# A bidirectional selective scan on one Trainium2 core: the scan reads its drive from PSUM, the states are added by transposes

## Chip, cores and metric

The kernel runs on one core of one Trainium2 chip. Five engines with instruction streams of their own share an on-chip memory (SBUF) and the accumulator memory (PSUM, eight banks of 512 f32 per partition): TensorE (PE) multiplies matrices, VectorE (DVE), ScalarE (ACT) and GpSimd (POOL) work element by element, SyncE (SP) starts DMA transfers. They meet through semaphores. The metric is the device time of one execution in microseconds; all arithmetic is f32 unless said otherwise, and an f32 matmul is two passes of PE in the trace (a transpose is one).

## The reference

Tokens [128, 128] are embedded to h [128 sequences, 128 steps, 64 features] and go through attentions, expert layers and, as the last layer but one, a bidirectional Mamba block. Only that block is touched. For each of two directions (the second sees the features flipped):

```python
xin, z = split(x @ in_w.T)                 # x = layernorm(h); 128 channels each
xc = silu(causal_conv4(xin) + conv_b)
dt_low, Bm, Cm = split(xc @ xproj_w.T)     # 4, 16, 16 columns
dt = softplus(dt_low @ dt_w.T + dt_b)
A = -exp(A_log)                            # [128 channels, 16 states]
def step(h, (dt_t, B_t, C_t, u_t)):        # over 128 time steps, for 16 states
    h = exp(dt_t * A) * h + dt_t * B_t * u_t
    y = sum over states of h * C_t
y = (y + D * xc) * silu(z)
out = y @ out_w.T
# block: h = h + (fwd(x) + flip(bwd(flip(x))) + x)
```

Here exp(dt·A) is called the decay and dt·B·u the drive of a state.

## The kernel before

A program of stages works on h, which stays in SBUF as [128 time steps, 128 sequences, 64]: column attention, an expert layer, ALiBi attention, another expert layer, periodic attention, a routed MLP, then `mamba`, then the towers. `mamba` starts with two blocks (constants, then the loops of all engines). It takes G = 4 sequences as a tile (512 columns of channels x time), 32 tiles, and for each tile SLOTS = 32 slots: 16 states of the first direction, 16 of the second. `sweep` (L118) runs tiles -1 to 32 on every engine and calls the engine's own `slot(j, n, p)` for each slot j; what stands in those functions, and at which j, is the order of work, written by hand. For tile n the slots scan, add and gate, while the same slots prepare tile n + 1 (f in the code) and normalize tile n + 2 (l).

In a slot, ACT computes the decay with an exponential whose per-partition scale is A (`decay`, L2426) into one of two PSUM buffers `decay_ps`. PE makes the drives of eight states at a time (`fill`, L2567): per 32-row block of time, matmuls of the transposed dt·u (`duT`) with block-diagonal B (`diag`) land in the four banks `drive_ps`, and ACT copies each bank into SBUF (`copy_drive`, L2438). DVE scans (`scan`, L2248) into a ring of RING = 8 states. POOL multiplies a state by its row of C (`weigh`, L2337), which SP broadcasts to all partitions by DMA (`read`, L2158, 1 MB for four states, two buffers), out of the rows that it wrote to DRAM (`write`, L2151). LAG = 4 slots later PE adds the state into `y_ps` by a matmul with the identity (`add_state`, L2577). When the 16 states of a direction are added, DVE forms y + D·u (`mix`, L2231), POOL gates it, PE projects it (`project_out`) and DVE adds it to h.

All other PE results of a tile pass through one bank, `ring_ps`, one after the other: the turned norm, the convolutions (L2494), the low projections, dt, B, z, the turned dt·u (L2536), the output. The softplus is put together from ACT's absolute value, exponential and logarithm (`logarithms`, L2413, which needs another function table than the rest, so a table load before and after it), DVE's `clipped` (L2212) and `round_off` (L2218), and POOL's four steps (L2307 to L2323). DVE builds `diag` from `ring_ps` and an eye (`diagonal`, L2224). The norm of tile n + 2 is spread over DVE, ACT and POOL slots.

## Time and profile before

| | us |
|---|---|
| median of three runs | 4911.02 (4908.84 to 4918.0) |
| the profiled execution | 4892.69 |
| its span, first to last instruction | 4891.0 |
| set-up block of the scan stage | 2363.4 to 2373.9 |
| first tile's preparation | 2373.9 to 2424.4 |
| from the first scan to the end of the last | 2424.4 to 4486.4, 2062.0 |

In the profile, busy time is the time in which an engine executed an instruction; "idle before" is the time for which it stood before one, put down to the instruction that released it. Times are microseconds from the span's start. The granted clock of PE is given as a share of its 2.4 GHz; its lower level, 1.2 GHz, is .50.

### The profile page before, as it was taken

The numbers are of one execution on the slowest core, as the hardware profiler recorded it, in microseconds if no ns is written. First come the engines' busy times: TensorE is split into PE (matmuls) and PEld (weight loads), VectorE is DVE, ScalarE is ACT, GpSimd is POOL, SyncE is SP. The second block draws the span as 40 slices with busy tenths as digits, with TensorE's granted clock in tenths as the row PEclk, the third lists the DMA queues.
The fourth block names the chain that finished last, engine by engine and source line by source line (L and its number), as shares of the span: only waits on it lengthen the run. The fifth ranks groups of instructions, "written<-read, shape, count | busy, mean of one in ns | idle before, by whom it ended". The sixth has DMA issues, their size and how long they took to land. (4 is left out here: it accounts for less than half of the span.)

```text
span 4891.0 us, 81756 instructions
## 1 busy us (share of the span) xinstructions
PE 4080.1 (83%) x27034; PEld 1924.3 (39%) x27034; DVE 3312.2 (68%) x4287; ACT 2874.9 (59%) x4538; POOL 2539.4 (52%) x2197
## 2 busy tenths in 40 slices
PE   5898888788887799788698888888888888897797
PEld 3466222344444222356333333333333333333232
DVE  3434666577776677565488888888888888887332
ACT  2332555466666344335477777777777777775354
POOL 7511000255555111235388888888888888887100
PEclk9998999899999899889799999999999999998899
DMA  3000000000000000000033333333333333332001
GB/s 79 15 1 10 22 0 0 5 2 2 2 2 2 1 0 0 0 0 0 27 135 128 128 130 130 136 132 130 130 130 121 130 131 138 130 130 104 0 0 35
DMA packets 79229, 293.22 MB, mean 60 GB/s; under 512 B 37386, under 2 KB 41876, under 8 KB 46100
## 3 DMA queue, kind: packets, MB, share of 16 engines
q1 hardware_dynamic: 74900, 286.16, 16.1%
q0 software_dynamic: 4096, 4.20, 0.4%
q8 instruction: 116, 1.90, 0.2%
q14 instruction: 117, 0.96, 0.1%
HBM read 284.04 MB, written 6.29 MB: 59 GB/s over the span
## 5 line engine op out<-in xcount | busy, mean ns | idle before, releaser
L2337 POOL TENSOR_TENSOR G_state<-G_state,G_c_wide 128x512 f32<-128x512 f32 x1024 | 1294.3, 1281 | 372.8 <-DVE G_state L2248 364.8
L2248 DVE TENSOR_TENSOR_SCAN G_state<-G_decay_ps,G_drive 128x512 f32<-128x512 f32 x1024 | 1200.3, 1206 | 140.5 <-ACT G_decay_ps L2426 139.8
L2577 PE MATMUL G_y_ps<-G_state,ident 128*128 128x512 f32 x2048 | 1088.6, 638 | 17.7 <-DVE G_mixed L2231 17.2
L2438 ACT COPY G_drive<-G_drive_ps 128x512 f32<-128x512 f32 x1024 | 597.9, 584 | 185.7 <-PE G_drive_ps L2567 103.5
L2577 PEld LDWEIGHTS G_y_ps<-G_state,ident 128*128 128x128 f32 x2048 | 344.7, 194 | 452.8 <-issue 336.7
L2567 PE MATMUL G_drive_ps<-G_diag,G_duT 32*128 32x256 f32 x4096 | 321.8, 432 | 173.9 <-ACT G_drive L2438 173.0
L2426 ACT ACTIVATE G_decay_ps<-G_dt,G_af 128x508 f32<-128x508 f32 x512 | 351.6, 687 | 115.7 <-DVE G_state L2248 89.1
L2426 ACT ACTIVATE G_decay_ps<-G_dt,G_ab 128x508 f32<-128x508 f32 x512 | 354.3, 692 | 71.9 <-DVE G_state L2248 71.9
L2567 PEld LDWEIGHTS G_drive_ps<-G_diag,G_duT 32*128 32x128 f32 x4096 | 199.1, 198 | 387.0 <-ACT G_drive L2438 370.7
L1226 POOL TENSOR_TENSOR C_e<-C_e 128x512 f32<-128x512 f32 x128 | 162.6, 1270 | 262.9 <-ACT C_e L1286 262.9
L869 DVE TENSOR_TENSOR L0m_hid<-L0m_hid,L0m_cw_ps 128x1024 f32<-128x1024 f32 x128 | 156.1, 1220 | 134.4 <-PE L0m_cw_ps L1008 106.2
L1292 ACT COPY C_eT<-C_eT_ps 128x512 f32<-128x512 f32 x256 | 150.9, 589 | 151.5 <-PE C_eT_ps L1365 151.5
L949 ACT ACTIVATE L1m_hid<-L1m_hid_ps,L_ffn_b 128x1024 f32<-128x1024 f32 x128 | 142.7, 1115 | 160.1 <-PE L1m_hid_ps L986 160.0
L1365 PE MATMUL C_eT_ps<-ident,C_e 128*128 128x128 f32 x1024 | 167.0, 286 | 74.5 <-ACT C_eT L1292 74.5
L949 ACT ACTIVATE L0m_hid<-L0m_hid_ps,L_ffn_b 128x1024 f32<-128x1024 f32 x128 | 142.6, 1114 | 143.8 <-PE L0m_hid_ps L986 143.4
L869 DVE TENSOR_TENSOR L1m_hid<-L1m_hid,L1m_cw_ps 128x1024 f32<-128x1024 f32 x128 | 156.2, 1220 | 102.8 <-PE L1m_cw_ps L1008 95.6
L902 POOL TENSOR_TENSOR L0m_rstd<-L0m_var,neg_half 128x8 f32<-128x8 f32 x16 | 26.2, 1637 | 367.7 <-DVE L0m_var L793 367.7
L2856 DVE TENSOR_TENSOR H_two<-H_two,H_w_pair 128x1024 f32<-128x1024 f32 x64 | 78.4, 1225 | 193.5 <-ACT H_two L2885 193.5
L1156 DVE TENSOR_REDUCE C_top<-C_s_ps 128x8 f32<-128x1024 f32 x128 | 156.2, 1220 | 59.2 <-PE C_s_ps L1354 59.2
L1160 DVE TENSOR_TENSOR C_e<-C_s_ps,C_top 128x1024 f32<-128x1024 f32 x128 | 156.7, 1224 | 22.6 <-DVE C_top L1156 18.1
L1365 PEld LDWEIGHTS C_eT_ps<-ident,C_e 128*128 128x128 f32 x1024 | 107.4, 141 | 146.3 <-ACT C_eT L1292 100.9
L902 POOL TENSOR_TENSOR L1m_rstd<-L1m_var,neg_half 128x8 f32<-128x8 f32 x16 | 26.2, 1637 | 251.7 <-DVE L1m_var L791 251.7
(437 smaller groups left out, 8061.5 us busy)
## 6 DMA issues: line engine op xcount, KB each, us to landing
G_c_wide<-G_c_rows SPq DMA_DIRECT2D x256, 1024.0 KB, 4.6
h<-in_positions_dram SPq DMA_DIRECT2D x1, 4096.0 KB, 12.6
out_dram<-h SPq DMA_DIRECT2D x1, 4096.0 KB, 20.7
As_rows<-in_L_tok_W_dram,A_ids POOLq DMA_INDIRECT x128, 2.4
G_c_rows<-G_low SPq DMA_DIRECT2D x64, 32.0 KB, 4.4
L_ffn_w<-in_L_ffn_W_dram SPq DMA_DIRECT2D x6, 256.0 KB
C_alibi<-in_alibi_dram SPq DMA_DIRECT2D x1, 464.0 KB, 3.1
H_w<-in_L_ffn_W_dram SPq DMA_DIRECT2D x2, 128.0 KB
```

The lines of the kernel that those rows point to most:

```text
L869: nc.vector.tensor_tensor(hid[:, e % 4, :, :], hid[:, e % 4, :, :], cw_ps[:, :, :], ALU.mult).then_inc(gated, 1)
L949: nc.scalar.activation(hid[:, e % 4, :, :], hid_ps[:, e % 2, :, :], ACT.Gelu, bias=b1[:, e:e + 1]).then_inc(hid_ready, 1)
L1156: nc.vector.tensor_reduce(top[:, r, :, :], s_ps[:, :, r, :, :], X, ALU.max).then_inc(top_ready, 1)
L1160: nc.vector.tensor_tensor(e[:, q % 2, r, :, :, :], s_ps[:, :, r, :, :], bc(top[:, r, :, :], T), ALU.subtract).then_inc(shifted, 1)
L1226: nc.gpsimd.tensor_tensor(e64[:, :, :, :], e[:, q % 2, r, :, :, 0:64], e[:, q % 2, r, :, :, 64:128], ALU.add).then_inc(e64_ready, 1)
L1365: ins = nc.tensor.transpose(eT_ps[:, j, :], e[:, q % 2, r, j, u, :], ident[:, :])
L2248: nc.vector.tensor_tensor_scan(state[:, slot % RING, :], decay_ps[:, slot % 2, :, :].rearrange("p g t -> p (g t)"), drive[:, slot // HALF ...
L2337: nc.gpsimd.tensor_tensor(here, here, c_wide[:, slot // QUAD % 2, slot % QUAD, :], ALU.mult).then_inc(weighted, 1)
L2426: nc.scalar.activation(decay_ps[:, slot % 2, :, 1:], dt[:, k * (1 + p), :].rearrange("p (g t) -> p g t", g=G)[:, :, 1:], ACT.Exp, scale=S[ ...
L2438: nc.scalar.copy(dst, src).then_inc(drive_copied, 1)
L2567: ins = nc.tensor.matmul(drive_ps[:, b, (g % 2) * HALF * BLK:(g % 2 + 1) * HALF * BLK], duT[rows, k, g, :], diag[rows, k, g, side * HALF:( ...
L2577: nc.tensor.matmul(y_ps[:, :], ident[:, :], state[:, slot % RING, :], start=(s == 0), stop=(s == NST - 1)).then_inc(summed, 1)
```

## The change

The drives are scanned where PE puts them. `drive_ps` becomes one bank per sequence; a bank holds 128 steps of four states, interleaved, so that a state's drive is a view with a stride of four elements over all four banks. `fill` runs once per quad of four slots, with matmuls of 128 columns, block by block, the four sequences (32 rows each) next to each other; it waits until the quad before has been scanned. `copy_drive` is gone. The decays go to eight buffers in SBUF, the ring holds 16 states, and the additions follow at least LAG = 6 slots behind by a table `due` (five in a quad in quads 2 to 5, three in the others). A state is added by four transposes into `y_ps[:, k]`, one bank per direction, now with time on the partitions; u·D is put there first by a matmul with a diagonal matrix (`skip_input`), so that `mix` falls away. DVE gates (`gate`), PE turns the result back (`turn_gated`), ACT copies it (`copy_gated`), and one `project_out` a tile accumulates both directions.

There are two ring banks, `ring0` and `ring1`, and two tanh buffers. The norm of all tiles stands in a function `scan_norm` ahead of the stage (eight chunks of 16 sequences; the result goes to DRAM, and SP fetches a tile at a time). The block diagonals are made by DMA: `lay` writes B into a zeroed DRAM array (4096 rows of 64 bytes a tile), `spread_blocks` reads it back as 1 MB per direction. The C rows are written by four DMAs a direction in place of one. The bias of dt is an extra row of its matmul. POOL has six steps a tile beside its weighs. The memsets of the set-up grow by `state`, the larger decays (4096 elements in place of 1024) and rows of `low`. Weights are loaded in one more group.

```diff
@@ mamba, constants
-    RING = 8
-    LAG = 4
+    RING = 16
+    DEEP = 8
+    QUADS = SLOTS // QUAD
+    LAG = 6
+    per_slot = [n for q in range(QUADS) for n in ((1, 1, 1, 2) if q in (2, 3, 4, 5) else (0, 1, 1, 1))]
+    due = [list(range(sum(per_slot[:j]), sum(per_slot[:j + 1]))) for j in range(SLOTS)]
...
-        drive_ps, decay_ps = ps("drive_ps", [P, P // BLK, COLS]), ps("decay_ps", [P, 2, G, T])
-        y_ps, ring_ps = ps("y_ps", [P, COLS]), ps("ring_ps", [P, COLS])
+        decays = sb("decays", [P, DEEP, G, T])
+        drive_ps, y_ps = ps("drive_ps", [P, BLKS, COLS]), ps("y_ps", [P, 2, COLS])
+        ring0, ring1 = ps("ring0", [P, COLS]), ps("ring1", [P, COLS])
@@ SP
                for n in range(TILES):
+                    more = n + 1 < TILES
+                    read(n, 0, 0)
+                    read(n, 0, 1)
+                    write(n, 1)
+                    if n + 2 < TILES:
+                        fetch(n + 2)
+                    read(n, 0, 2)
+                    read(n, 0, 3)
+                    read(n, 1, 0)
+                    read(n, 1, 1)
+                    if more:
+                        write(n + 1, 0)
+                        lay(n + 1)
+                    read(n, 1, 2)
+                    if more:
+                        spread_blocks(n + 1, 0)
+                    read(n, 1, 3)
+                    if more:
+                        spread_blocks(n + 1, 1)
@@ DVE
                def scan(slot, n):
                    m = n * SLOTS + slot
-                    if slot % HALF == 0:
-                        dve.wait_ge(drive_copied, m + HALF)
+                    if slot % QUAD == 0:
+                        dve.wait_ge(filled, n * QUADS + slot // QUAD + 1)
                    dve.wait_ge(decay_ready, m + 1)
                    wait_reuse(dve, summed, m - RING + 1)
-                    nc.vector.tensor_tensor_scan(state[:, slot % RING, :], decay_ps[:, slot % 2, :, :].rearrange("p g t -> p (g t)"),
-                                                 drive[:, slot // HALF % 2, slot % HALF, :, :, :].rearrange("p g b t -> p (g b t)"),
+                    fed = drive_ps[:, :, :].rearrange("p g (t s) -> p (g t) s", s=QUAD)[:, :, slot % QUAD]
+                    nc.vector.tensor_tensor_scan(state[:, slot % RING, :], decays[:, slot % DEEP, :, :].rearrange("p g t -> p (g t)"), fed,
                                                 0.0, ALU.mult, ALU.add).then_inc(scanned, 1)
@@ ACT
                def decay(slot, n, p):
-                    wait_reuse(act, scanned, m - 1)
+                    wait_reuse(act, scanned, n * SLOTS + slot - DEEP + 1)
@@ PE
+                def project_z(k, n, p, more):
+                    if more:
+                        pe.wait_ge(clip_ready, (n + 1) * 2 + k + 1)
...
+                def fill(quad, n):
+                    k, part = quad // (QUADS // 2), quad % (QUADS // 2)
+                    if part == 0:
+                        pe.wait_ge(duT_ready, n * 2 + k + 1)
+                        pe.wait_ge(diag_in[k], 16 * G * (n + 1))
+                    wait_reuse(pe, scanned, n * SLOTS + quad * QUAD)
+                    for b in range(BLKS):
+                        for g in range(G):
+                            rows = slice(g * BLK, (g + 1) * BLK)
+                            ins = nc.tensor.matmul(drive_ps[:, g, b * P:(b + 1) * P].rearrange("p (j s) -> p j s", s=QUAD), duT[rows, k, b, :],
+                                                   diag[rows, k, b, :, part * QUAD:(part + 1) * QUAD], start=True, stop=True)
                    ins.then_inc(filled, 1)
...
                def add_state(slot, n):
-                    nc.tensor.matmul(y_ps[:, :], ident[:, :], state[:, slot % RING, :], start=(s == 0), stop=(s == NST - 1)).then_inc(summed, 1)
+                    for g in range(G):
+                        ins = nc.tensor.matmul(y_ps[:, k, g * P:(g + 1) * P], state[:, slot % RING, g * P:(g + 1) * P], ident[:, :], start=False,
+                                               stop=(s == NST - 1 and g == G - 1), is_transpose=True)
+                    ins.then_inc(summed, 1)
```

On PE, in the middle of a tile of the loop, the kernel before has this (L2577 an addition, L2567 half of a fill of eight states, the others steps of the next tile):

```order
L2577 MATMUL G_y_ps<-G_state,ident 128x512 x2
L2515 MATMUL G_ring_ps<-G_xprojf,G_u 128x16 x4
L2577 MATMUL G_y_ps<-G_state,ident 128x512
L2567 MATMUL G_drive_ps<-G_diag,G_duT 128x256 x8
L2577 MATMUL G_y_ps<-G_state,ident 128x512
L2525 MATMUL G_ring_ps<-G_xp,G_inf 128x512
L2577 MATMUL G_y_ps<-G_state,ident 128x512 x3
L2567 MATMUL G_drive_ps<-G_diag,G_duT 128x256 x8
```

The changed kernel has this on PE from the first projection of z (slot 10) to the fill of the sixth quad (slot 20); L2646 is an addition (four transposes each), L2630 a whole quad's fill, L2581 z, L2565 B turned, L2537 the norm turned:

```order
L2581 MATMUL G_ring0<-G_inf,G_xp 128x128 x4
L2646 MATMUL G_y_ps<-ident,G_state 128x128 x12
L2630 MATMUL G_drive_ps<-G_diag,G_duT 128x128 x16
L2646 MATMUL G_y_ps<-ident,G_state 128x128 x4
L2581 MATMUL G_ring1<-G_inb,G_xp 128x128 x4
L2646 MATMUL G_y_ps<-ident,G_state 128x128 x16
L2630 MATMUL G_drive_ps<-G_diag,G_duT 128x128 x16
L2646 MATMUL G_y_ps<-ident,G_state 128x128 x4
L2565 MATMUL G_ring0<-ident,G_low 128x32 x8
L2537 MATMUL G_ring1<-ident,G_xn 128x128 x2
L2646 MATMUL G_y_ps<-ident,G_state 128x128 x16
L2630 MATMUL G_drive_ps<-G_diag,G_duT 128x128 x16
```

A whole fill now stands before each quad, and the second projection of z stands behind the fill of the fourth.

On DVE the kernel before mixes other steps among single scans; the scan is printed as SCALAR_TENSOR_TENSOR (L2248). Slots 11 to 17:

```order
L2212 TENSOR_SCALAR G_positive<-G_ring_ps,G_dt_bf 128x512
L2248 SCALAR_TENSOR_TENSOR G_state<-G_decay_ps,G_drive 128x512 x2
L2212 TENSOR_SCALAR G_positive<-G_ring_ps,G_dt_bb 128x512
L2248 SCALAR_TENSOR_TENSOR G_state<-G_decay_ps,G_drive 128x512
L2218 TENSOR_SCALAR G_rounded<-G_mag 128x512
L2248 SCALAR_TENSOR_TENSOR G_state<-G_decay_ps,G_drive 128x512 x2
L2224 TENSOR_TENSOR G_diag<-G_ring_ps,G_eye 128x2048
```

The changed kernel, slots 0 to 23 (L2353 is the scan, L2312 silu of u, L2325 and L2331 the softplus, L2338 the gate, L2318 silu of z):

```order
L2312 SCALAR_TENSOR_TENSOR G_u<-G_th,G_ring0 128x512
L2353 SCALAR_TENSOR_TENSOR G_state<-G_decays,G_drive_ps 128x512 x4
L2312 SCALAR_TENSOR_TENSOR G_u<-G_th,G_ring1 128x512
L2353 SCALAR_TENSOR_TENSOR G_state<-G_decays,G_drive_ps 128x512 x4
L2325 SCALAR_TENSOR_TENSOR G_clip<-G_ring0,G_mag 128x512
L2331 TENSOR_SCALAR G_rounded<-G_mag 128x512
L2353 SCALAR_TENSOR_TENSOR G_state<-G_decays,G_drive_ps 128x512 x4
L2325 SCALAR_TENSOR_TENSOR G_clip<-G_ring1,G_mag 128x512
L2331 TENSOR_SCALAR G_rounded<-G_mag 128x512
L2338 TENSOR_TENSOR G_gated<-G_y_ps,G_zg 128x512
L2353 SCALAR_TENSOR_TENSOR G_state<-G_decays,G_drive_ps 128x512 x4
L2318 SCALAR_TENSOR_TENSOR G_zg<-G_th,G_ring0 128x512
```

The other steps now stand between quads of scans, not between single scans.

On ACT, the stretch around the logarithms (slots 13 to 15) of the kernel before:

```order
L2403 ACTIVATE G_mag<-G_ring_ps,G_dt_bb 128x512
L2407 ACTIVATE G_mag<-G_mag 128x512
L2426 ACTIVATE G_decay_ps<-G_dt,G_af 128x4x127
L2438 COPY G_drive<-G_drive_ps 128x2x8x32
L2413 ACT_TABLE_LOAD
L2413 ACTIVATE G_ln<-G_mag 128x512 x2
L2426 ACT_TABLE_LOAD
L2426 ACTIVATE G_decay_ps<-G_dt,G_af 128x4x127
```

and of the changed kernel (L2488 a decay, L2443 tanh of z, L2469 the logarithms, L2454 the copy of the turned B):

```order
L2488 ACTIVATE G_decays<-G_dt,G_af 128x4x127
L2443 ACTIVATE G_th<-G_ring0 128x512
L2488 ACTIVATE G_decays<-G_dt,G_af 128x4x127 x3
L2443 ACTIVATE G_th<-G_ring1 128x512
L2469 ACT_TABLE_LOAD
L2469 ACTIVATE G_mag<-G_mag 128x512 x2
L2488 ACT_TABLE_LOAD
L2488 ACTIVATE G_decays<-G_dt,G_af 128x4x127
L2488 ACTIVATE G_decays<-G_dt,G_ab 128x4x127 x3
L2454 COPY G_bt<-G_ring0 128x128
```

Both tanh of z have moved ahead of the logarithms, and the last decay of the first direction stands behind both table loads.

## Rows read from the trace of the kernel before

**Rows 1.** The page's head: the span.
```profile
span 4891.0 us, 81756 instructions
```
**Rows 2.** Stretches: length, busy of PE PEld DVE ACT POOL, clock, DMA, GB/s.
```profile
2373.90:2424.40 50.50, 30.16 (x97) 13.55 (x97) 14.35 (x23) 18.23 (x34) 12.16 (x10) 0.53 0.11 43
2424.40:4486.40 2062.00, 1811.38 (x8083) 789.49 (x8081) 1705.70 (x1640) 1546.60 (x2687) 1699.71 (x1363) 0.96 0.35 131
```
**Rows 3.** Waits, 2500 to 4300: waiting <- releaser: total, times, longest.
```profile
DVE G_mixed L2231 <- PE G_y_ps L2577: 59.6, 56, 1.4
...
DVE G_positive L2212 <- ACT G_mag L2403: 38.4, 56, 1.0
```
**Rows 4.** Groups, 2500 to 4300: busy, mean ns | idle before, releaser.
```profile
L2248 DVE TENSOR_TENSOR_SCAN G_state<-G_decay_ps,G_drive 128x512 f32<-128x512 f32 x885 | 1038.5, 1206 | 115.8 <-ACT G_decay_ps L2426 115.4
...
L2206 DVE SCALAR_TENSOR_TENSOR G_zg<-G_th,G_ring_ps 128x512 f32<-128x512 f32 x55 | 37.8, 687 | 73.0 <-ACT G_th L2392 73.0
...
L2218 DVE TENSOR_SCALAR G_rounded<-G_mag 128x512 f32<-128x512 f32 x56 | 28.0, 499 | 0.0
...
L2337 POOL TENSOR_TENSOR G_state<-G_state,G_c_wide 128x512 f32<-128x512 f32 x883 | 1117.6, 1282 | 317.2 <-DVE G_state L2248 309.9
...
L2426 ACT ACTIVATE G_decay_ps<-G_dt,G_af 128x508 f32<-128x508 f32 x442 | 303.4, 686 | 106.0 <-DVE G_state L2248 79.6 <-issue 24.9
L2375 ACT COPY G_xp<-G_ring_ps 64x256 f32<-64x256 f32 x108 | 39.7, 368 | 0.9
...
L2413 ACT ACTIVATE G_ln<-G_mag 128x512 f32<-128x512 f32 x56 | 32.2, 621 | 0.3
```
**Rows 5.** The timeline, 2974 to 2980 and 3003 to 3013: start, length.
```profile
2974.61 1.28 ACT L2413 ACT_TABLE_LOAD   x1
...
2979.09 1.22 DVE L2248 TENSOR_TENSOR_SCAN G_state<-G_decay_ps,G_drive 128x512 f32<-128x512 f32 x1 [2.88 <-ACT G_decay_ps L2426]
...
3003.19 3.44 DVE L2248 TENSOR_TENSOR_SCAN G_state<-G_decay_ps,G_drive 128x512 f32<-128x512 f32 x3
...
3004.64 1.25 POOL L2323 TENSOR_TENSOR G_du<-G_dt,G_u 128x512 f32<-128x512 f32 x1
...
3005.95 0.66 PE L2536 MATMUL G_ring_ps<-ident,G_du 128*128 128x128 f32 x4 [1.64 <-POOL G_du L2323]
...
3009.57 0.74 PEld L2567 LDWEIGHTS G_drive_ps<-G_diag,G_duT 32*128 32x128 f32 x16 [0.99 <-ACT G_drive L2438]
3009.57 1.15 PE L2567 MATMUL G_drive_ps<-G_diag,G_duT 32*128 32x256 f32 x16 [0.16 <-ACT G_drive L2438]
...
3012.02 1.99 PE L2494 MATMUL G_ring_ps<-G_xp,G_conv 128*128 128x512 f32 x4
```
**Rows 6.** The clock: a fill after a lull of PE, and transposes of another stage.
```profile
2979.70:2983.10 3.40, 3.40 (x18) 1.67 (x18) 3.40 (x3) 1.72 (x4) 2.51 (x2) 0.50 0.21 39
...
2979.62 2.08 PE L2567 MATMUL G_drive_ps<-G_diag,G_duT 32*128 32x256 f32 x16 [3.92 <-ACT G_drive L2438]
...
450.40:453.80 3.40, 3.40 (x16) 3.40 (x17) 0.50 0.00 0
453.90:460.70 6.80, 6.80 (x49) 6.80 (x48) 1.00 0.00 0
```
**Rows 7.** Two copies of DVE out of PSUM, strided and contiguous: min/median/max.
```profile
L639 DVE COPY h<-Ax_ps x8: 690/692/692, 452.4 to 461.0; 128x512 f32<-128x512 f32 x8
...
L468 DVE COPY Av_v<-Av_ring_ps x32: 690/692/693, 247.9 to 428.4; 128x512 f32<-128x512 f32 x32
```
**Rows 8.** A norm of 16 sequences in the towers, and a memset.
```profile
4510.13 2.90 POOL L2713 TENSOR_TENSOR H_rstd<-H_var,H_half 128x16 f32<-128x16 f32 x1 [5.06 <-DVE H_var L2694]
...
4513.06 1.23 DVE L2698 TENSOR_TENSOR H_xn_all<-H_xc,H_rstd 128x1024 f32<-128x1024 f32 x1 [3.01 <-POOL H_rstd L2713]
...
2364.64 0.91 DVE L2107 MEMSET G_decay_ps<- 128x1024 f32 x1 [0.21 <-issue]
```
**Rows 9.** The page's DMA issues: times, KB each, from issue to landing.
```profile
G_c_wide<-G_c_rows SPq DMA_DIRECT2D x256, 1024.0 KB, 4.6
```

More of the change, by code:

```diff
@@ L2015 @@
 BLK = 32
+BLKS = P // BLK
 HALF = NST // 2
 QUAD = 4
+LOW = 2 * NST + RANK
 def constants_G(c):
-    c["block_eye"] = np.tile(np.eye(BLK, dtype=np.float32), (P // BLK, 1))
+    pass
 def loads_G(nc, S, A, sb, load, zeroed):
-    load(sb("G_eye", [P, BLK])[:, :], A["block_eye"][:, :])
     for k, c in enumerate(DIRS):
@@ L2085, in mamba @@
-        diag = sb("diag", [P, 2, G, NST, BLK])
-        drive = sb("drive", [P, 2, HALF, G, P // BLK, BLK])
+        low = sb("low", [LOW + 1, 2, BLKS, G, BLK])
+        mag, clip = sb("mag", [P, 2, COLS]), sb("clip", [P, 2, COLS])
+        rounded = sb("rounded", [P, 2, COLS])
+        dt, duT = sb("dt", [P, 3, COLS]), sb("duT", [P, 2, BLKS, P])
+        bt = sb("bt", [P, 2, BLKS, NST])
+        diag = sb("diag", [P, 2, BLKS, BLK, NST])
         state = sb("state", [P, RING, COLS])
         c_wide = sb("c_wide", [P, 2, QUAD, COLS])
-        mixed = sb("mixed", [P, COLS])
+        gated, mixed = sb("gated", [P, COLS]), sb("mixed", [P, 2, COLS])
@@ L2105, in _ @@
             def _(dve):
+                nc.vector.memset(state[:], 0.0).then_inc(zeros_set, 1)
+                nc.vector.memset(decays[:], 0.0)
                 nc.vector.memset(xp[:], 0.0)
-                nc.vector.memset(decay_ps[:], 0.0)
                 nc.vector.memset(ones[:], 1.0)
+                nc.vector.memset(low[2 * NST:, :, :, :, :], 1.0)
                 for k, c in enumerate(DIRS):
@@ L2137, in _ @@
             def _(sp):
+                sp.wait_ge(zeros_set, 1)
+                for k in range(2):
+                    whole = blocks[k].rearrange("b g w -> (b g w)").rearrange("(p w) -> p w", p=P)
+                    sp.dma_start(whole, state[:, :, :].rearrange("p s c -> p (s c)")[:, 0:G * BLKS * BLK * (BLK + 1) * NST // P]).then_inc(rows_in, 16)
                 sp.wait_ge(setup_a, 12)
@@ L2287, in slot @@
+                    if exists(n - 1):
+                        if j == 12:
+                            gate(1, n - 1)
+                        if j == 28:
+                            add_out(n - 1)
+                    if exists(n):
                         if j == 16:
-                            diagonal(0, f)
-                        if j == 23:
-                            diagonal(1, f)
-                    if exists(n):
+                            silu_z(0, n)
+                            silu_z(1, n)
+                        if j == 24:
+                            gate(0, n)
@@ L2400, in magnitude, with copy_bt, exponential @@
+                def copy_bt(n):
+                    act.wait_ge(bt_ps, n + 1)
+                    wait_reuse(act, blocks_written, 16 * G * n)
+                    nc.scalar.copy(bt[:, :, :, :].rearrange("p k b s -> p (k b) s"), ring0[:, 0:4 * BLKS * NST].rearrange("p (a c s) -> p a c s", c=2, s=NST)[:, :, 1, :]).then_inc(bt_ready, 1)
+                def exponential(k, n):
                     kk = n * 2 + k
                     act.wait_ge(dt_ps, kk + 1)
-                    wait_reuse(act, dt_chain, (kk - 1) * 2 - 1)
@@ L2528, in turn_du @@
+                def turn_du(k, n, more):
                     pe.wait_ge(du_ready, n * 2 + k + 1)
                     if k == 0:
[L2530 to L2536 removed]
+                        pe.wait_ge(bt_ready, n + 1)
+                    else:
+                        if more:
+                            pe.wait_ge(xp_ready, n + 2)
+                        wait_reuse(pe, h_done, n - 1)
+                    for b in range(BLKS):
+                        ins = nc.tensor.transpose((ring1 if k else ring0)[:, b * P:(b + 1) * P], clip[:, k, b * P:(b + 1) * P], ident[:, :])
@@ L2612, in slot @@
+                    if exists(n) and j == 25:
+                        turn_gated(0, n, exists(f))
+                    if exists(l) and j == 28:
+                        convolve(0, l, p)
+                    if exists(f) and j == 29:
+                        turn_du(1, f, exists(l))
+                    for a in due[j]:
+                        tile, back = (n, a - LAG) if a >= LAG else (n - 1, a - LAG + SLOTS)
                         if exists(tile):
-                            fill(half, pair, tile)
@@ L3007, in _ @@
         def _(sp):
-            sp.wait_ge(loaded, count)
+            for loaded, count in started:
+                sp.wait_ge(loaded, count)
 def build(nc, A, out):
```

609 lines of the change are left out of this document (296 added, 313 removed).

## Prediction

> **What bounds the kernel now.** I read the page's head first, then the stretches, then the waits, then single rows. The profiled execution took 4892.7 us with a span of 4891.0 [rows 1]; the median of the runs is 4911.0, so every sum below is made against 4892.7 and multiplied by 4911.0 / 4892.7 = 1.0037 at the end. The scan stage runs from the first scan to the last in 2062.0 us for 32 tiles, 64.4 us a tile, behind a first-tile part of 50.5 [rows 2]. In the 2062.0 no engine is full: TensorE (PE) is busy 1811.4, or 56.6 a tile, GpSimd (POOL) 53.1, VectorE (DVE) 53.3, ScalarE (ACT) 48.3. So the reader has to look for waits that pass from engine to engine. In the 1800 us from 2500 to 4300, about 27.7 tiles, DVE waits 115.4 for decays and 73.0 for zg's tanh [rows 4], 59.6 for a finished y and 38.4 for the magnitude [rows 3]; POOL waits 309.9 for scans [rows 4]. The largest of DVE's has a face: at 2974.61 ACT loads a function table (1.28), takes two logarithms, loads the other table, and the scan at 2979.09 starts 2.88 late [rows 5]; only two decays fit into PSUM ahead of it. The stage is a ring of small waits around engines that are 75 to 88% busy.
>
> **What goes.** The 32 copies of the drive a tile leave ACT, and with them the reason why ACT is nearly as busy as the rest; it falls to some 35 a tile. DVE loses two diagonals, the norm and the mixing, and gets two gates. It then holds 32 scans of 1.206 = 38.6 and eleven others of .35 to .69 (6.9): 45.5 a tile. POOL keeps 32 weighs of 1.282 [rows 4] and six steps of some 1.3 (1.25 at 3004.64 [rows 5]): 48.8. PE: an addition is now two passes over 512 columns; four such passes take 1.99 with the drain of the last in a convolution [rows 5], so a pass is some .43, an addition .86, 27.5 a tile. Four transposes move 512 columns once: .43 to .44, if they stream like a pass; 49 transposes in a row take 6.80 [rows 6], so .56 at most: 14.1 to 17.9 a tile. What PE holds beside additions and fills (8 x 1.15 = 9.2 [rows 5]) is 19.9 of the 56.6 now, partly at the lower clock; by passes at .43 for 512 columns the same steps are 13.7 afterwards (two convolutions 4.1, the projections 6.8, the small transposes 2.8). With 1.7 for the skip matmuls PE comes to 38.7 a tile, at most 49.
>
> **The new path.** The drive lies in four banks, once: the fill of a quad waits for the fourth scan of the quad before, and the first scan of the next quad waits for the fill. DVE and PE take turns there, eight times a tile. Three scans in a row take 3.44 and the spacing is so (3.44 - 1.206) / 2 = 1.115 [rows 5], so four with the last one's end take 3 x 1.115 + 1.206 = 4.55. The fill now takes 16 passes of 256 columns in 1.15 [rows 5]; afterwards 32 passes of 128, as many columns. I take 1.15; the bound above is 1.8, if each of the eight rounds is held by its weight loads (16 loads span .74 and overlap two deep now [rows 5]), which would add .65 x 8 = 5.2 a tile. The hand-off between engines is .06 (POOL ends at 3005.89, PE starts at 3005.95 [rows 5]), twice .1 with rounding up. So 8 x (4.55 + 1.25) = **46.4**. DVE's other work stands mostly at the quads' heads, where it hides in the 1.25: the two silu_u, the first clip with its rounding. The head of the fourth quad has clip, rounding and gate (.69 + .50 + .69 = 1.88 [rows 4]), .6 too long, that of the fifth two silu_z, .1 too long: **47.1**.
>
> **Late decays.** ACT may run seven slots ahead, but its order sends it into waits for PE, which stands behind the fills. The order now has tanh of the second z, table, two logarithms, table, and only then the last decay of the first direction. That z can be projected only after the second clip, in the same gap. I count from the last scan before the fourth quad: fill to 1.2, an addition to 1.65, z, behind its wait, to 2.7 with its drain, tanh .6, like a logarithm, to 3.3, table 1.28 to 4.55, two logarithms 1.24 to 5.8, table to 7.1, decay .69 to 7.75 [rows 4, 5]. The fourth scan of that quad would want it at about 5.3: **2.5** late. In the same manner the decay behind the second exponential is some .9 late, the one behind copy_bt and the four spreads (4 x .37 [rows 4]) .7, the one behind the second convolution's turn .95. Together **5.0**; the table pair itself remains as it was, so none of this is below zero. In the sixth quad PE itself is too full (five additions, both transposed parts), some .6.
>
> **The clock.** Now, while PE idles behind the table pair (3.92 us), the granted clock falls to .50 for the next 3.4 us [rows 6], that is 1.2 instead of 2.4 GHz; the fill there takes 2.08 instead of 1.15. Afterwards a PE lull of that kind is likely once or twice a tile; each doubles a fill and what follows: I put **3** a tile, bounds 0 and 7.5 (all eight fills at the lower level). Sum: 47.1 + 5.0 + .6 + 3 = **55.7 a tile**, 32 x 55.7 = 1782, 280 less than 2062. The scan's operands change places: decay from SBUF, drive from PSUM with a stride of four elements. A DVE copy that reads PSUM 512 bytes apart takes 692 ns, the contiguous one 692 [rows 7]; I put the stride at nothing.
>
> Transposes alone bring the clock up and hold it: line 633 has .50 in 450.4 to 453.8 and 1.00 from 453.9 to 460.7 [rows 6]. The Trainium skill, page "TensorE: Matmul & The Clock Gate", section "Part 4: PE-mode transpose", says that full clock does not engage in transpose mode, as it does not count as PE-busy in the same way. By that rule the additions would leave the clock low; by the row they keep it up. I go with the row, which is the same kernel's own.
>
> **Serial parts.** The norm moves ahead of the stage: eight chunks of 16 sequences, each bound by POOL: a power of 2.90 [rows 8] and an addition of 1024 elements, 2 x 1.28, 5.45 together, 43.6 in all; a head of five DVE or ACT steps of some 1.2 [rows 8] and a tail of scaling, addition and store, some 13: **+57**, bounds 45 and 70. Set-up: 1024 elements are zeroed in .91 [rows 8], so state (8192) costs 7.3, decays 3072 more 2.7, low .9: **+11**; if SBUF is written faster, 4. The first tile loses its norm and gains the write of the blocks: 50.5 to some 35, **-15**, bounds -25 and +5. Together +53. 4892.7 - 280 + 53 = 4666, times 1.0037 = 4683; to the nearest ten, and a little up for the unevenness of the last tiles, **4690**.
>
> **Rivals.**
> *Nothing is late (faster).* With eight decays ahead ACT could be early enough, and PE without lulls. Then POOL is the bound, 48.8 and a little, 49.5 a tile: 4892.7 + 53 - (2062 - 1584) = 4468, times 1.0037 = 4484. For it: ACT has 20 us a tile less to do. Against it: the order itself puts the logarithms behind a PE projection behind a fill. Chance .17.
> *The transfers bind.* Eight 1 MB reads of C a tile take 4.6 each from issue to landing [rows 9], and a buffer that has come free is needed again one quad later, 8 us now and 7 afterwards, so 2.4 are left over. The change puts two 1 MB block reads a tile and 4096 rows of 64 bytes into the same queue ahead of such reads. If either holds a C read up by some 4.5, POOL stands still for 2.1 twice a tile, some 60 a tile: 4892.7 + 53 - (2062 - 1920) = 4804, times 1.0037 = 4822. Chance .14.
> *The clock stays down (slower).* PE in short bursts between waits is granted .50 in the first-tile part (.53 over 50.5 us at 60% busy [rows 2]). If that is the steady state, PE's least 38.7 becomes 77.4 a tile and is the bound: 2477 for the stage, 4892.7 + 53 + 415 = 5361, times 1.0037 = 5380. The kernel turns slower when a tile costs over 64.4 - 53 / 32 = 62.7, 7.0 more than forecast: PE's work at the lower clock for about six tenths of the stage. For it: each quad has a wait of PE on four scans. Against it: additions run on behind POOL meanwhile, and the clock is .96 over the stage now. Chance .09. A strided scan that costs .22 us more would reach the same point (32 x .216 = 6.9); against it [rows 7]. Chance .04. By the rule of the Trainium skill on transposes the time would be this rival's, 5380.
> *The change does not remove the wait for drives:* it changes it from ACT's copies to PE's fill; that is in the forecast as the 1.25.
>
> **How the numbers follow.** Forecast (52 to 59 a tile, 4565 to 4790) .56, faster rival .17, transfers .14, slower .13. Eight in ten: from below the POOL bound, 4465, to 61 a tile, 4860; the slower cases stay outside with a few hundredths at either end. A difference of .2% is about what a measurement of this kernel can tell from none. Faster .84, within .2% .03, slower .13.
>
> **What will show it.** Scans in groups of four with 1.25 of waiting for the fill between, DVE's chief wait naming drive_ps with some 10 us a tile; a second wait on decays, some 5 a tile, in the third, fourth, fifth and last quad of a tile; granted clock above .85; POOL's wait on scans down from 309.9 to under 150; a stretch of some 57 ahead of the stage. Wrong would be: fills of over 1.8 or a clock near .5 throughout, scans longer than 1.25, or POOL waiting for c_wide.

## The result and the profile after

The changed kernel takes 4873.48 us (median of four runs, 4869.5 to 4874.2) where the kernel before takes 4909.93 on the same chip: a ratio of 0.9924, interval 0.9907 to 0.9942. It is faster, by 36 us; 220 were forecast, and the time lies above the range's end at 4860. The links of the forecast's chain can be found in the trace one by one, but a term was missing from its sum.

The page's head and its two queues that carry instructions and not data, for the changed kernel (packets, MB, share of the DMA engines' time):

```profile
span 4871.4 us, 94527 instructions
...
q8 instruction: 256, 4.19, 0.4%
q14 instruction: 55, 0.45, 0.0%
```

The same stretches as in [rows 2] (length, busy time of PE, PEld, which is PE's weight loads, DVE, ACT, POOL, granted clock, DMA share, GB/s). The first is everything from the end of the stage before to the first scan, the second the scans up to the start of the last one:

```profile
2366.00:2484.00 118.00, 20.81 (x76) 8.00 (x76) 71.26 (x78) 22.77 (x36) 55.66 (x22) 0.55 0.22 72
...
2484.00:4466.20 1982.20, 1542.99 (x15150) 1180.35 (x15151) 1393.77 (x1367) 1048.53 (x1734) 1502.50 (x1208) 0.85 0.56 174
```

The last scan ends at 4467.4, so the scans take 1983.4 us, 79 less than the 2062.0 before; the first scan starts at 2484.0 instead of 2424.4, 60 later. ACT has lost 16 us a tile, PE 8, and PE has nearly twice the matmul passes (15150 for 8083).

The waits from 2500 to 4300 (waiting <- releaser: total, times, longest), against [rows 3, 4]:

```profile
POOL G_state L2407 <- DVE G_state L2353: 403.1, 236, 10.0
...
DVE G_state L2353 <- PE G_drive_ps L2630: 314.6, 163, 9.8
...
DVE G_state L2353 <- ACT G_decays L2488: 214.8, 128, 3.3
...
PE G_drive_ps L2630 <- issue: 109.4, 26, 5.9
...
POOL G_state L2407 <- DMA G_c_wide<-G_c_rows: 35.5, 20, 3.4
```

Before its scans DVE now waits for two things only: the fill, as forecast, but up to 9.8 us at a time where 1.25 was forecast for each; and late decays. The fourth line is the new thing: PE stands before a fill for "issue", that is for nothing that the trace shows, 26 times, twice in each of 13 rounds of the loop, up to 5.9 us.

The groups that answer to [rows 4], and the two of PE (busy, mean ns of one | idle before, releaser):

```profile
L2407 POOL TENSOR_TENSOR G_state<-G_state,G_c_wide 128x512 f32<-128x512 f32 x919 | 1151.2, 1276 | 438.5 <-DVE G_state L2353 403.1 <-DMA G_c_wide<-G_c_rows 35.5
L2353 DVE TENSOR_TENSOR_SCAN G_state<-G_decays,G_drive_ps 128x512 f32<-128x512 f32 x917 | 1056.0, 1203 | 529.5 <-PE G_drive_ps L2630 314.6 <-ACT G_decays L2488 214.8
L2646 PE MATMUL G_y_ps<-ident,G_state 128*128 128x128 f32 x3672 | 552.7, 298 | 0.0
...
L2630 PE MATMUL G_drive_ps<-G_diag,G_duT 32*128 32x128 f32 x7328 | 327.4, 319 | 401.1 <-DVE G_state L2353 291.7 <-issue 109.4
...
L2331 DVE TENSOR_SCALAR G_rounded<-G_mag 128x512 f32<-128x512 f32 x57 | 62.7, 1099 | 0.0
```

A scan takes 1203 ns with its strided drive, 1206 before: the stride costs nothing that can be seen. The rounding takes 1099 where it took 499.

Two places of the timeline, PE, DVE and ACT (start, length, idle before). First the head of the fourth quad (the time between the last scan of one quad and the first of the next) and what follows it:

```profile
3001.03 1.17 PE L2630 MATMUL G_drive_ps<-G_diag,G_duT 32*128 32x128 f32 x32 [0.17 <-DVE G_state L2353]
...
3002.72 1.16 PE L2581 MATMUL G_ring<-G_inb,G_xp 64*128 64x128 f32 x8
3002.89 3.43 DVE L2353 TENSOR_TENSOR_SCAN G_state<-G_decays,G_drive_ps 128x512 f32<-128x512 f32 x3
...
3003.80 1.97 PE L2646 MATMUL G_y_ps<-ident,G_state 128*128 128x128 f32 x16
3003.91 0.60 ACT L2443 ACTIVATE G_th<-G_ring 128x512 f32<-128x512 f32 x1 [1.97 <-PE G_ring L2581]
...
3008.28 0.72 ACT L2488 ACTIVATE G_decays<-G_dt,G_af 128x508 f32<-128x508 f32 x1
...
3009.03 1.22 DVE L2353 TENSOR_TENSOR_SCAN G_state<-G_decays,G_drive_ps 128x512 f32<-128x512 f32 x1 [2.71 <-ACT G_decays L2488]
...
3010.30 2.09 PE L2630 MATMUL G_drive_ps<-G_diag,G_duT 32*128 32x128 f32 x32 [4.53 <-DVE G_state L2353]
```

This is the forecast's chain, link by link: fill 1.17 (1.15 was taken), z, tanh, tables and logarithms, a decay that is 2.71 late (2.5 was taken), then a fill at the lower clock (.50 granted from 3010.3 to 3012.4), 2.09, after 4.53 us without work for PE. Four additions (16 transposes) take 1.97, .49 each, between the .44 and .56 of the forecast.

Then the start of a tile, with a round of the loop behind it:

```profile
2971.20 1.22 DVE L2353 TENSOR_TENSOR_SCAN G_state<-G_decays,G_drive_ps 128x512 f32<-128x512 f32 x1 [1.88 <-ACT G_decays L2488]
...
2976.15 1.64 PE L2630 MATMUL G_drive_ps<-G_diag,G_duT 32*128 32x128 f32 x18 [5.47 <-issue]
2980.65 1.23 PE L2630 MATMUL G_drive_ps<-G_diag,G_duT 32*128 32x128 f32 x14 [2.87 <-issue]
...
2982.13 2.33 DVE L2353 TENSOR_TENSOR_SCAN G_state<-G_decays,G_drive_ps 128x512 f32<-128x512 f32 x2 [9.13 <-PE G_drive_ps L2630]
```

PE stops for 5.47 before this fill, though the scan that it has to wait for is over at 2972.42, 3.7 earlier, and for 2.87 in its middle, after 18 of 32 passes, where nothing in the program makes it wait. DVE loses 9.13. This is so in every second tile: from one tile's first scan to the next's the trace has 59.6, 66.5, 59.8, 66.8, 59.6, 66.0 us and so on through the loop, whose body is two tiles; the last tile that is written out ahead of the loop takes 58.2, and the loop's first, which no jump precedes, 58.4. In the kernel before neighbours differ by about 1 us.

The trace counts the instructions of PE between two jumps of the loop: 1138 before, 2013 after. And the instruction queue q8 moves during the loop, 2800 to 4200: before has no transfer in it there, after has 111 (of 16 KB), some ten in each round of 126 us; in the runs below q8 follows the length of PE's body. (The other instruction queue, q14, with transfers of 8 KB, moves less than before; which engine it serves is not shown.) In the changed kernel:

```profile
q1 hardware_dynamic: 92027, 237.63, 54.9%
q8 instruction: 111, 1.82, 0.6%
q14 instruction: 7, 0.06, 0.0%
```

and in the kernel before:

```profile
q1 hardware_dynamic: 26216, 182.24, 34.6%
q14 instruction: 59, 0.48, 0.1%
```

The theory was then: the loop body no longer stays with PE, the jump back has to wait for its target to be fetched. Rivals: the block transfers into `diag` (the first fill of a tile waits for them), or the jump itself.

### The profile page after: what moved, and what is told of

It is laid out like the page before. It is cut to its first block and busy times, and to the rows that moved or that the text cites. A ratio compares the mean times of both kernels' runs of the same rounds, so it can differ in the third digit from the quotient of the medians.

```text
span 4871.4 us, 94527 instructions
## 1 busy us (share of the span) xinstructions
PE 3803.1 (78%) x34074; PEld 2313.6 (47%) x34106; DVE 3052.3 (63%) x4044; ACT 2380.3 (49%) x3586; POOL 2384.8 (49%) x2053
## 3 DMA queue, kind: packets, MB, share of 16 engines
q0 software_dynamic: 4096, 4.20, 0.5%
## 5 line engine op out<-in xcount | busy, mean ns | idle before, releaser
L2353 DVE TENSOR_TENSOR_SCAN G_state<-G_decays,G_drive_ps 128x512 f32<-128x512 f32 x1024 | 1178.5, 1203 | 570.2 <-PE G_drive_ps L2630 342.6
L2630 PE MATMUL G_drive_ps<-G_diag,G_duT 32*128 32x128 f32 x8192 | 364.1, 319 | 440.5 <-DVE G_state L2353 329.6
L2646 PE MATMUL G_y_ps<-ident,G_state 128*128 128x128 f32 x4096 | 618.1, 299 | 0.9 <-POOL G_state L2407 0.9
L2646 PEld LDWEIGHTS G_y_ps<-ident,G_state 128*128 128x128 f32 x4096 | 515.9, 155 | 145.2 <-issue 102.3
L2630 PEld LDWEIGHTS G_drive_ps<-G_diag,G_duT 32*128 32x128 f32 x8192 | 303.9, 215 | 501.0 <-DVE G_state L2353 349.4
L2488 ACT ACTIVATE G_decays<-G_dt,G_af 128x508 f32<-128x508 f32 x512 | 337.7, 709 | 1.6 <-DVE G_state L2353 1.2
L2488 ACT ACTIVATE G_decays<-G_dt,G_ab 128x508 f32<-128x508 f32 x512 | 332.1, 710 | 0.7
L902 POOL TENSOR_TENSOR L0m_rstd<-L0m_var,neg_half 128x8 f32<-128x8 f32 x16 | 26.2, 1637 | 368.6 <-DVE L0m_var L793 368.6
L2551 PE MATMUL G_ring<-G_xp,G_conv 128*128 128x512 f32 x256 | 165.7, 781 | 0.0
L2475 ACT COPY G_duT<-G_ring 128x512 f32<-128x512 f32 x64 | 37.5, 586 | 261.8 <-PE G_ring L2594 261.8
```

What stands on the lines that cost most here:

```text
L2353: nc.vector.tensor_tensor_scan(state[:, slot % RING, :], decays[:, slot % DEEP, :, :].rearrange("p g t -> p (g t)"), fed, 0.0, ALU.mult, A ...
L2488: nc.scalar.activation(decays[:, slot % DEEP, :, 1:], dt[:, k * (1 + p), :].rearrange("p (g t) -> p g t", g=G)[:, :, 1:], ACT.Exp, scale=S ...
L2551: ins = nc.tensor.matmul(ring[:, :], conv[:, k, j, :], xp[:, p, :, at:at + T], start=False, stop=(j == 1))
L2630: ins = nc.tensor.matmul(drive_ps[:, g, b * P:(b + 1) * P].rearrange("p (j s) -> p j s", s=QUAD), duT[rows, k, b, :], diag[rows, k, b, :, ...
L2646: ins = nc.tensor.matmul(y_ps[:, k, g * P:(g + 1) * P], state[:, slot % RING, g * P:(g + 1) * P], ident[:, :], start=False, stop=(s == NST ...
```

## Experiments

Each kernel below ran beside the kernel before on one chip (median 4903 to 4907), and the ratios are to that. The changed kernel is taken at 4873 from its own pair above, so a few us in a difference to it mean nothing.

**PE's program without a loop.** In the changed kernel, and as a control in the kernel before:

```diff
-                sweep(pe, slot, SLOTS)
+                sweep_flat(slot, SLOTS)
...
+def sweep_flat(slot, slots):
+    for n in range(-1, TILES + 1):
+        for k in range(slots):
+            slot(k, n, n % 2)
```

> The changed kernel with PE's program of the scan stage written out for all 34 tiles in place of a loop over two; the other engines keep their loops. Theory: PE's loop body holds about 2010 instructions in the changed kernel (1140 before), is fetched anew in every round, and the jump back costs some 7 us every second tile (tiles of 59.6 and 66.6 us alternate in the trace). Then 14 jumps x 7 = some 98 us go: about 4775 us, and tiles stop alternating. Rival: the first fill of a tile waits for the block transfer (diag), or the fetch itself is too slow; then the time stays within 20 us of 4873, or rises, as code written out has to be fetched as well.

> The kernel before with PE's program of the scan stage written out instead of looped, the control for the same edit on the changed kernel. Theory: its loop body of some 1140 PE instructions stays on the chip, its tiles alternate by 1 us only, so nothing is gained: within 15 us of before. Rival: writing out helps any such loop (no waits against registers, no jump): 60 us or more below before.

Written out, the changed kernel takes 4739.3 (ratio 0.9668, interval 0.9647 to 0.969), 134 less. Its tiles are 57.8 to 58.4 us long without alternation, the first fill of a tile takes 1.17 in each, and the scans last 1845.8. That is more than the 98 expected, as the tiles in between, without a jump, had also been longer (59.5 and more, now some 58). The kernel before gains nothing: 4916.2, ratio 1.0008 (0.9999 to 1.0018). Code that is written out is fetched as well (91 transfers in q8 from 2800 to 4200) and PE's fills do not wait for it: here a fetch in sequence hides, one behind a jump does not. The diag rival falls with this, since those transfers are the same in this version.

**How long a body may be.** Lengthened in the kernel before, with eight or sixteen small matmuls ahead of each fill:

```diff
                    wait_reuse(pe, drive_copied, at * 4)
+                    for _ in range(8):   # or 16
+                        nc.tensor.matmul(drive_ps[:, 0, 0:4], duT[0:BLK, k, 2 * pair, :], diag[0:BLK, k, 2 * pair, side * HALF, 0:4], start=True, stop=True)
```

> The kernel before with eight matmuls of 4 columns put ahead of each fill; what they write is overwritten by the fill. PE's loop body grows from some 1140 to 1650 instructions. Both theories: only the matmuls' own time, 16 passes a fill of some .03 to .06 us, partly in PE's waits: 20 to 120 us more than before, tiles alternate by about 1 us, few instruction transfers in the loop.

> The same with sixteen such matmuls ahead of each fill: a body of some 2160 instructions. Theory (a body beyond what PE's side holds is fetched anew in each round): on top of twice the time that eight add, every second tile is 5 to 10 us longer than its neighbour, 14 times, and instruction transfers rise to some 250. Rival (PE's fetching has nothing to do with the length): twice what eight add and no alternation.

As a measure of time this failed, and both expectations with it: the small matmuls cost 683 and 1687 us (5590.5 and 6593.9), and PE is then the bound (2608.6 busy of 2745.4 in the first). Alternating tiles could not be seen under that. As a measure of fetching it is clear: with a body of 1650 instructions q8 has no transfer from 2800 to 4200, with 2160 it has 66 (some 250 were expected over the whole run, which has 271). And the trace with 2160 shows PE standing for "issue" once behind each of the six jumps of that stretch, some 5 us after it:

```profile
PE G_ring_ps L2491 <- issue: 6.7, 6, 2.3
```

With 1650, and in the kernel before itself, PE never waits for "issue" there. So length alone brings the stall about, in the kernel before too. That it is about 1 us here and 8 in the changed kernel was not taken apart.

Then the other way, with the changed kernel's body shortened:

```diff
-                    for b in range(BLKS):
+                    for b in range(BLKS if isinstance(n, int) else BLKS - 1):   # or BLKS - 2
```

> The changed kernel (with its loop) where the fills of the 28 looped tiles make three of the four time blocks; a quarter of the drives is left out there, everything else is done. PE's loop body falls from some 2010 to 1760 instructions. Theory (a body that fits is not fetched anew): instruction transfers fall from 256 to some 130, tiles stop alternating, and the long tiles lose their 7 us; with .3 us less for each of 224 fills (65 us) the time falls by 65 + 98 to 134, to some 4680 to 4710. Rival (the jump itself, or the waits against registers, cost what the written-out version saved): only the fills' 65 us, some 4805, and tiles still alternate.

> The changed kernel (with its loop) where the fills of the 28 looped tiles make two of the four time blocks; half of the drives is left out there. PE's loop body is 1501 instructions. A body of 1650 (the padded kernel before) had no instruction transfers in its loop, one of 1757 (three blocks) had about ten in each round, as had 2013. Theory (the long tile comes from fetching a body that does not stay): no transfers in the loop, the first head's fill no longer stalls (3.1 to 3.5 us on average in the versions that fetch), tiles stop alternating; 224 fills shorter by another .4 each and 80 to 110 us from the heads: 4803 falls to some 4630 to 4690. Rival (the jump itself costs it, whatever is fetched): tiles still alternate by 4 us or more, some 4750.

With three blocks (1757 instructions) the time is 4803.1, the rival's number, tiles still alternate (57 to 61 and 61 to 65), and q8 still has 105 transfers from 2800 to 4200: the body still does not stay. With two blocks (1501) it is 4617.2, 186 less, below what was expected (the fills at the lower clock, 1.58 on average in the fifth quad with three blocks, shorten to 1.07 as well); tiles in the loop are 53.1 to 54.1 long, the first fill starts .06 after the last scan and takes .73 on average, and q8 from 2800 to 4200 is down to

```profile
q8 instruction: 7, 0.11, 0.0%
```

The loop jumps as before, so the jump itself costs nothing that can be seen. In these kernels the limit lies between 1650 and 1757 recorded PE instructions in the body; whether it also depends on where the body starts in a block of 16 KB was not tried. The Trainium skill, page "Runtime: NRT & Kernel Launch", section "Instruction fetch mechanics", says that PE's instruction memory is 128 KiB, 2048 instructions, filled in blocks of 16 KiB, and that a taken branch whose target isn't there has to wait for a fetch. The wait behind a jump and the block agree with the trace; the size doesn't serve as a limit for a loop here, since bodies of 2013 and 1757 recorded instructions are under 2048 and were fetched anew.

**Late decays.** ACT's order, around the logarithms:

```diff
-                        if j == 14:
+                        if j == 18:
                            tanh_z(1, n, exists(f))
...
-                        if j == 14:
+                        if j == 18:
                            logarithms(f)
```

and around the last slots of a tile and slot 18:

```diff
-                        if j == 18:
+                        if j == 19:
                            copy_bt(f)
...
-                        if j == 30:
+                        if j == 31:
                            copy_duT(1, f)
...
-                        if j == 18:
+                        if j == 19:
                            spread(l, p)
-                        if j == 30:
+                        if j == 31:
                            tanh_u(0, l)
```

> The changed kernel with ACT's second tanh of z and the two logarithms after the decay of slot 18 instead of 14. Theory: the scan of slot 15 starts 2.8 us late because its decay stands behind the logarithms, and PE falls to the lower clock meanwhile (the fill of the fifth quad takes 2.09 in place of 1.17); both go: 3.7 x 32 = some 118 us less, about 4755. Rival: the wait only moves to the scan of slot 19 or to POOL's time step: within 30 us of 4873.

> The changed kernel with ACT's copies behind slot 18 (B turned, the four spreads) after the decay of slot 19, and those behind slot 30 (second dt*u, tanh of the next u) after the decay of slot 31. Theory: the scans of slots 19 and 31 start 1.7 and 2.1 us late for their decays; 3.8 x 32 = 120 us less at most, but half of it is given back where the moved copies delay the next tile's first scan: about 4810. Rival: all is given back, within 15 us of 4873.

> The three edits together. If they are independent, their gains add: 98 + 118 + 60 = 276 us less, about 4600, a tile of some 54.5 us. If POOL then binds (48.8 us a tile) or a wait is common to two of them, less of it is seen: 4640 to 4700.

The first gives 4790.0 (ratio 0.9768, 0.9743 to 0.9793), 83 less. The scan of slot 15 follows its neighbour at 1.11 us, where it stood 3.95 behind; the fill of the fifth quad takes 1.22 on average instead of 2.07, as PE no longer idles. Of the 118 some third is given back, most of it at the heads of the second and the seventh quad; POOL's wait for C rows, 35.5 us in the changed kernel from 2500 to 4300, is 201.1 in this version. The second gives 4823.2 (0.9832, 0.981 to 0.9854), 50 less: slots 19 and 31 are on time, and a part moves to the heads of the sixth quad and the next tile, as expected. All three edits take 4623.5 (0.9423, 0.9405 to 0.944), 250 less, where the single gains add to 267: they are nearly independent. A tile takes 54.5.

**The transfers.** With the three edits together this is the largest wait of POOL (2500 to 4300):

```profile
POOL G_state L2413 <- DMA G_c_wide<-G_c_rows: 217.4, 85, 5.7
```

and its timeline shows where, in a tile's last quad and in the next one's first:

```profile
3017.28 10.06 POOL L2413 TENSOR_TENSOR G_state<-G_state,G_c_wide 128x512 f32<-128x512 f32 x8
3030.12 4.96 POOL L2413 TENSOR_TENSOR G_state<-G_state,G_c_wide 128x512 f32<-128x512 f32 x4 [2.78 <-DMA G_c_wide<-G_c_rows]
3038.56 3.73 POOL L2413 TENSOR_TENSOR G_state<-G_state,G_c_wide 128x512 f32<-128x512 f32 x3 [3.47 <-DMA G_c_wide<-G_c_rows]
```

Both are behind a 1 MB block read in SP's order. In this trace the 63 C reads issued right behind a block read land after 10.1 us (median), the other 193 after 4.8. Three edits look at the order, the amount and the time that a read has; with four buffers SP's order changes too, so that reads are issued up to four quads ahead (not shown):

```diff
@@ one block read moved into the next tile, behind its second C read
                    write(n, 1)
+                    if n > 0:
+                        spread_blocks(n, 1)
...
-                    if more:
-                        spread_blocks(n + 1, 1)
@@ block transfers for the first tile only (lay and spread_blocks)
+                    if n > 0:
+                        return
@@ four buffers of C rows
-        c_wide = sb("c_wide", [P, 2, QUAD, COLS])
+        c_wide = sb("c_wide", [P, QUAD, QUAD, COLS])
...
-                    wait_reuse(sp, weighted, (at - 1) * QUAD)
+                    wait_reuse(sp, weighted, (at - 3) * QUAD)
```

> The three edits together, and the second direction's 1 MB block read moved from the end of a tile into the next one, behind its second C read. Theory: in the version with three edits POOL waits 217 us in 2500 to 4300 for C rows, mostly behind the block reads; half of that goes, 1.5 to 3 us a tile: 50 to 95 us less, about 4550. Rival: the transfers are bound by their sum (10 MB a tile), and the wait only moves to another C read: within 20 us of 4623.

> The three edits together, with the block writes and reads made for the first tile only; later tiles use its block diagonals, so B is wrong there and all else is done. Theory (POOL's waits for C rows come from these transfers in the same queue): POOL's wait for C falls from 217 us to under 60, the sixth head's wait with it, and a tile from 54.5 to 50 to 51.5: 4623 falls to some 4490 to 4530. Rival (C reads are late by themselves, since POOL catches up faster than one buffer is read): over half of the wait stays, 4580 or more.

> The three edits together, with four buffers of C rows instead of two, so that a read is issued four quads ahead (27 us) in place of two, and the block transfers stand among those reads. Nothing is left out. Theory (the reads are late because a buffer comes free only one quad, 4.9 to 6.8 us, ahead of its use, and a block read stands in between): POOL's wait for C goes from 217 us to under 40 and a tile from 54.5 to 51 or 52: some 4530. Rival (the DMA engines are full): the wait stays over 150 and the time within 20 us of 4623.

Moving one read gains nothing: 4633.4 (0.9432, 0.9415 to 0.9448), and the wait is still 203.5; the theory that this read's place alone is the cause is wrong. Without the block transfers it is 4553.1 (0.929, 0.927 to 0.9311) and the wait 7.9 (2500 to 4200): the theory's wait, and a time 23 above its range. With four buffers and all the transfers it is 4568.5 (0.9322, 0.9299 to 0.9345), some 38 above what was expected: POOL's weighs wait for scans only, and tiles take 51.5 to 51.8, some of them 53 and more. So the reads are late with two buffers, and not because the DMA engines are full: their share is .65 in that version, .64 with two buffers, and its C reads right behind a block read still take 8.8, but nobody waits for them. With two buffers a C read has less than a quad's time, 5.0 us where POOL catches up (10.06 for eight weighs): enough for the 4.8 of a read by itself, not for the 10.1 of one behind a block read.

Four buffers of C, ACT's order and PE without a loop make the best version that was run, 4568 us: 335 less than before, 305 less than the change as it was made.

## Why the prediction was wrong

In profiled times the forecast was 4666 and the result some 4873, 207 more: 201 of it in the scan stage (1782 against 1983.4), 7 ahead of it.

- **The missing term, 138 us.** Without the refetched loop the stage is 1845.8 instead of 1983.4. The step that failed is the sum "47.1 + 5.0 + .6 + 3 = 55.7 a tile": it put the fetching of PE's instructions at nothing, without a reason. It priced what PE's instructions do and never counted them. The working says "afterwards 32 passes of 128, as many columns" of the fill, and has four transposes for an addition of two passes: the columns stay or halve, the passes double, each with its weight load. What was at hand was the instruction queue on the page, and in the trace no instruction transfer in the loop of before; the limit of a body was not known from any run. No rival said this either. The time lies outside the range for this reason: without the loop it is 4739.3, inside it.
- **Late decays, sized at 5.0, were 6.9** (in the version without the loop, mean distance of a scan to the one before, less 1.115, over tiles 4 to 27: .6, 2.8, 1.7 and 1.8 in slots 11, 15, 19 and 31). Slot 15 was right (2.5 forecast); slots 19 and 31 were taken at .7 and .95, about half. For slot 31 the trace of the changed kernel shows why: at 2964.01 the eighth fill takes 1.66 and the convolution behind it 2.94, partly at the lower clock, where 1.2 and 2.0 were counted. For slot 19 it was not taken apart. The 1.9 a tile are 61 of the remaining 64 us; the heads' surplus below, some 12, is made up by the last two tiles, which prepare less (55.0 and 49.4).
- **The heads were right in sum, in part by luck.** Eight times 1.25 with .7, .6 and 3 for the clock make 14.3 a tile; without the loop the eight distances add to 24.3, less 8 x 1.206 makes 14.7. The parts differ: the fifth and eighth fills ran at the lower clock part of the time (1.82 and 1.86 in place of 1.17, 1.3 a tile together), less than the 3, and the two heads with a rounding have .68 between the fill's end and the scan, the others .21 to .25, where the rounding takes 1.10 instead of .50. The weight loads do not hold the fill: 1.17, not 1.8.
- **The serial parts were right, the norm by luck.** Norm 2366.4 to 2424, 58 for 57, but of that POOL's eight chunks are 50.6, where 43.6 were counted (a power took 3.82 in place of 2.90, an addition 2.34 in place of 2.56), and head and tail 7 in place of 13; set-up 2426.3 to 2447, 21, so 10.5 more, for 11; first tile 35.5 for 35. What is missing to 59.6 lies between the blocks, some 6 us.
- **The rivals.** POOL's bound of 49.5 was not reached; most tiles of the best version take 51.5 to 51.8. The transfers rival did not decide in the kernel as changed (35.5 us in 1800). Its mechanism came up as soon as other waits were gone, and its hold-up of some 4.5 was near: 10.1 less 4.8 makes 5.3. PE's busy time, which is not in the sum, was 48.2 a tile at a clock of .85 and 44.3 in the best version at .95, where 38.7 was forecast (the "at most 49" adds up to 47.7 from its terms). The clock is below full at the fills behind lulls; at 3003.80 sixteen transposes take .123 each at a granted clock of 1.00, no longer than the .139 at full clock in [rows 6]. So the rule of the Trainium skill that I set aside ("TensorE: Matmul & The Clock Gate", "Part 4: PE-mode transpose") did not show here either.
- **The signs.** The fill is DVE's chief wait (314.6 us in some 28 tiles, 11 a tile, stalls included), and decays are late in the slots that were named, as forecast. POOL's wait for scans was to fall under 150 and rose to 403.1; without the loop it is 266.4. That sign, fills of over 1.8 on average in a tile's first and fifth quad (3.49 and 2.07) and a clock no higher than .85 spoke against the forecast.

## What to carry to other kernels

Count instructions, not only columns and microseconds: an edit that leaves an engine's work the same but doubles its instructions can push a loop body out of what stays with the engine, and then every round pays at the jump, here some 10 us in 126. The sign of it in a profile is an idle time ascribed to "issue" in the middle of a group that waits for nothing, once a round and not in each tile, and instruction transfers that go on through a loop. Such transfers alone are no proof: written-out code has them too. When several waits stand in line behind each other, an edit's gain shows only after the others are gone, and the next wait then comes from a place that was harmless, so look at slack (a buffer's free time against a transfer's time) and not at today's wait.

## What the runs showed of the hardware

- A loop body of 1650 recorded PE instructions was not fetched again, one of 1757 was, with some nine transfers of 16 KB a round. The body of 2013 cost 138 us in 13 jumps back. Straight code of the same kind was fetched all the time (91 transfers in 1400 us) at no cost that can be seen.
- A DVE operation from SBUF to SBUF can be held up until POOL's own operation is over. In the norm of the changed kernel the variance's 128x16 step took .17 us when POOL stood still, and also while POOL computed a power; it took 1.55 when it came during POOL's addition, and ended with it:

```profile
2376.19 0.17 DVE L2093 TENSOR_SCALAR G_var<-G_total_sq 128x16 f32<-128x16 f32 x1
...
2380.22 2.34 POOL L2118 TENSOR_TENSOR h<-h,G_xn_chunk 128x1024 f32<-128x1024 f32 x1
2381.05 1.55 DVE L2093 TENSOR_SCALAR G_var<-G_total_sq 128x16 f32<-128x16 f32 x1
...
2407.65 3.82 POOL L2115 TENSOR_TENSOR G_rstd<-G_var,G_half 128x16 f32<-128x16 f32 x1
2409.86 0.17 DVE L2093 TENSOR_SCALAR G_var<-G_total_sq 128x16 f32<-128x16 f32 x1
```

  The rounding's 1099 ns instead of 499 are the same thing. With POOL idle, in the first tile, it takes .42; in the loop it ends some .28 behind the weigh that was running when it came:

```profile
2466.82 0.42 DVE L2331 TENSOR_SCALAR G_rounded<-G_mag 128x512 f32<-128x512 f32 x1
...
3001.47 0.90 DVE L2331 TENSOR_SCALAR G_rounded<-G_mag 128x512 f32<-128x512 f32 x1
...
3052.97 1.49 DVE L2331 TENSOR_SCALAR G_rounded<-G_mag 128x512 f32<-128x512 f32 x1
```

  At 3001.47 the weigh had .61 to go, at 3052.97 1.21. In the kernel before, where POOL's operation mostly began later than the rounding or had some .3 to go, it took .40 to .60. The scans did not stretch: 1.20 beside a busy POOL, 1.22 beside an idle one.
- Matmul passes of four columns in one 32-row group, one after the other, start .112 us apart at full clock and .213 at the lower one. A fill's passes of 128 columns go to the four row groups in turn, and four of them start in each .112: 32 take 1.17 us. The small matmuls' cost of 683 us is .17 for each of their 4096 passes, more than the .112, as the clock fell too (.83 granted in the stage, .96 before) and waits came with it.
